# First attention of a two-layer transformer kernel: output projection in four pieces, rest keys' values as four small products

## The chip, the cores and the metric

One core of a Trainium2 chip runs the whole program. The metric is the device time of one execution in microseconds (us), from the first to the last instruction and what lies around it. The engines are TensorE (PE in the profile, with its weight loads as PEld), VectorE (DVE), ScalarE (ACT), GpSimd (POOL) and SyncE (SP), which issues most DMAs. Each engine runs its own instructions in order and waits on semaphores for the others.

## The reference

Four chunks (the batch) of 512 tokens by 128 features go through four residual stages. What matters here is the first, an attention with 16 heads of 64 over 154 context rows of 96 features: 150 ordinary keys, and 4 image keys with a softmax of their own:

```python
x = x + xattn0(layernorm(x), ctx)      # low-rank terms on q, k, v and Wo
x = x + ffn0(layernorm(x))             # 16 routed experts, top 8 by sigmoid score + bias, and one shared expert
x = x + xattn1(layernorm(x), ctx)      # 16 heads of 8, then a two-layer block
x = x + ffn1(layernorm(x))             # 8 experts
# xattn0, per chunk and head:
#   o = softmax(q @ k.T / 8) @ v + softmax(q @ k_img.T / 8) @ v_img ;  out = concat(o) @ Wo + bo
```

## The kernel before

Weights are folded first. Then the first attention runs over the four chunks, b = 0 to 3. `chunks` (L444) writes chunk 0 and chunk 3 out, and runs chunks 1 and 2 as a loop. A chunk has four groups g of four heads, and a group four steps i, so a chunk has sixteen slots (g, i). Every engine walks the same slots in its own order.

In slot (g, i) TensorE first makes the scores of the next slot (`score`, L1066: six products, for two of the four token tiles and one pair of heads), then the value products of the slot if it has any, then turns head i of the group before with four transposes (`turn_head`, L1092; in slot 3 also the rest keys of all four heads), then the slot's other events. VectorE takes the scores' maxima (`scan`, L770), the reciprocals of the denominators (`recip`, L799, in slots 0 and 2), copies turned heads out of PSUM into probs_t and, for the rest keys, probs_rt (`turn_out`, L805), and then the events of the slot before. ScalarE takes the exponentials (L663), four a slot, and then the slot's events. GpSimd multiplies a head by its reciprocals (`norm_head`, L532).

The events of the slots stand in `layer0_slots` (L94). They alternate between two PSUM banks, work[0] and work[1], in the order of that list (`uses_of`, L116), and an event waits until its bank's last user is done. K are the keys of the next group (two events, split into a high part by ScalarE and a low part by VectorE), V0, V1 and VR the values, IM the image scores, XT the turned input of the next chunk, and P the value products. Event Pg.0 in slot (g, 0) and Pg.1 in slot (g, 1) belong to the group two before. Each has two products of a head's 128 main keys (probs_t) by its 64 values, one for each half of the 128 output columns (L1021). A third, with 128 rows and 128 columns, adds the rest keys (L1023). The values of the rest keys stand in v_rem, which holds zeros outside the two heads' own blocks of 32 rows by 64 columns, so one product serves two heads. ScalarE copies a P event's bank into mixed_t (L625).

The rest of a chunk's work falls in the next chunk's slots: WO, the output projection of all four token tiles in one block of 32 products (L1050) in slot (1, 3), added to the tokens by VectorE (L718), which then starts the layer norm; XN, the turned normalized tokens, in (2, 2); GT and GTT, the gate's logits, in (2, 3) and (3, 0), after which VectorE routes (`routing`, L744, a chain of small dependent operations); CT, the turned shares of the experts, in (3, 3). After chunk 3 the same events follow in `LAYER0_END`, the later ones inside the first chunk of the first mixture of experts (`END_TENSOR`, L1191).

Of the kernel before, what the change touches and what calls it, by code (L numbers as in the profile page):

```python
# [25 lines left out]
ALU = mybir.AluOpType  # L26
# [67 lines left out]
def layer0_slots(post, nxt):  # L94

    return {
        (0, 0): ["P0.0", "IM"] * post, (0, 1): ["P0.1"] * post + ["K1.0"], (0, 2): ["K1.1"], (0, 3): [],
        (1, 0): ["P1.0"] if post else ["IM"], (1, 1): ["P1.1"] * post + ["K2.0"], (1, 2): ["K2.1", "V0", "V1"],
        (1, 3): ["VR"] + ["WO"] * post,
        (2, 0): ["P2.0"], (2, 1): ["P2.1", "K3.0"], (2, 2): ["K3.1"] + ["XN"] * post, (2, 3): ["GT"] * post,
        (3, 0): ["P3.0"] + ["K4.0"] * nxt + ["GTT"] * post, (3, 1): ["P3.1"] + ["K4.1"] * nxt,
        (3, 2): ["XT"] * nxt, (3, 3): ["CT"] * post,
    }
# [4 lines left out]
LAYER0_END = ["P0.0", "P0.1", "P1.0", "P1.1", "WO", "XN", "GT", "GTT", "CT"]  # L113
# [20 lines left out]
VEC_MARKS = {(0, 1): 10, (1, 1): 33, (1, 0): 25}  # L134
# [24 lines left out]
def program(nc, a, out):  # L159
# [8 lines left out]
    with stack:  # L168
# [38 lines left out]
        with ExitStack() as l0:  # L207
            xt_cur = [sb(l0, f"xt_cur{n}", [P, SEQ], F32R) for n in range(2)]
            wqk = sb(l0, "wqk", [CD, HEADS, D])
            wv = sb(l0, "wv", [CD, INNER])  # L210
            wv_img = sb(l0, "wv_img", [CD, INNER])
            wo = sb(l0, "wo", [P, PAIRS, D])
            k_img = [sb(l0, f"k_img{n}", [P, BATCH, HEADS, IPA], F32R) for n in range(2)]
            v_rem = sb(l0, "v_rem", [P, GROUPS, 2, 2, DH])
# [6 lines left out]
            mixed_t = sb(l0, "mixed_t", [P, PAIRS, SEQ])  # L221

        with ExitStack() as prep:
            sb(prep, "pad_prep", [P, 2 * SEQ + HEADS * D + 2 * INNER + PAIRS * D + 2 * BATCH * HEADS * IPA + GROUPS * GH * DH
                                  + 2 * NT * GH * RPAD + 2 * 8 * ORG + 2 * GH * NT * ORG])
# [27 lines left out]
        with ExitStack() as f0:  # L253
# [5 lines left out]
            shares0 = sb(f0, "shares0", [P, RING0, 2, SEQ])  # L259
            h0_hi = [sb(f0, f"h0_hi{n}", [P, SEQ], F32R) for n in range(SPLITS)]  # L260
            h0_lo = [sb(f0, f"h0_lo{n}", [P, SEQ], F32R) for n in range(SPLITS)]
            y0_t = sb(f0, "y0_t", [P, SEQ])
# [19 lines left out]
        with ExitStack() as f1:  # L282
# [148 lines left out]
                 for f in ((0, 1), (1, 1), (1, 0))}  # L431
        USES = {f: uses_of(events) for f, events in FORMS.items()}
        FIRST_USES, END_USES = uses_of(LAYER0_FIRST), uses_of(LAYER0_END, LAYER0_END.index("WO") + 1)

        def uses_before(b):

            first, one, each, final = [(*u[1], u[2]) for u in (FIRST_USES, USES[0, 1], USES[1, 1], USES[1, 0])]
            if isinstance(b, int) and b == 0:
                return list(first)
            if isinstance(b, int) and b == BATCH:  # L440
                return [f + o + e * (BATCH - 2) + l for f, o, e, l in zip(first, one, each, final)]
            return [(b - 1) * e + (f + o) for f, o, e in zip(first, one, each)]

        def chunks(eng, body):  # L444

            body(0, 0, 1)
            with eng.Fori(1, BATCH - 1) as b:
                body(b, 1, 1)
            body(BATCH - 1, 1, 0)

# [10 lines left out]
        def place(event):  # L461

            return int(event[1]) % GROUPS, int(event[3])

# [53 lines left out]
        def attention0_pool(pool):  # L518
# [4 lines left out]
            nc.gpsimd.memset(v_rem[:], 0.0).then_inc(pool_const, 1)  # L523
# [25 lines left out]
            pool.wait_ge(pool_const, 4)  # L549
# [4 lines left out]
            def body(b, post, nxt):  # L554
# [9 lines left out]
                for g in range(GROUPS):  # L564
                    for i in range(GH):
                        if (g, i) == (0, 1) and nxt:
                            rstd(pool, var + 1, rstd_in)
                        if (g, i) == (2, 0) and post:
# [6 lines left out]
            chunks(pool, body)  # L575
# [7 lines left out]
        def attention0_scalar(act):  # L583
# [31 lines left out]
            def use(event, b, uses, before):  # L615
# [3 lines left out]
                if event in ("GT", "WO", "IM"):  # L619
                    return  # L620
                act.wait_ge(work_ready[bank], before[bank] + n)
                if kind == "P":

                    g, p = place(event)
                    nc.scalar.activation(mixed_t[:, 2 * ((g + 2) % 4) + p, :], held, ACT.Copy).then_inc(work_free[bank], 1)  # L625
# [8 lines left out]
                elif event == "CT":  # L634
                    settled(act)
                    nc.scalar.activation(row(share_rows, b - 1), held[0:E0, :], ACT.Copy).then_inc(work_free[bank], 1)
# [7 lines left out]
                elif event == "VR":  # L644
                    for i in range(GH):
                        rows = slice(RPAD * i, RPAD * i + RPAD)
                        last = nc.scalar.activation(v_rem[rows, :, i // 2, i % 2, :],
                                                    held[rows, 0:GROUPS * DH].rearrange("p (g d) -> p g d", g=GROUPS), ACT.Copy)
                    last.then_inc(work_free[bank], 1)

            act.wait_ge(pool_const, 4)
# [3 lines left out]
            def body(b, post, nxt):  # L655
                slots, uses, before = layer0_slots(post, nxt), USES[post, nxt], uses_before(b)
                for g in range(GROUPS):
                    for i in range(GH):
# [8 lines left out]
                        if (g, i) == ((0, 2) if post else (1, 2)):  # L667
# [10 lines left out]
            chunks(act, body)  # L678
# [26 lines left out]
        def attention0_vector(dve):  # L705
# [3 lines left out]
            def use(event, b, uses, before, var=None):  # L709
# [4 lines left out]
                if event == "WO":  # L714
                    settled(dve)
                    dve.wait_ge(work_ready[bank], before[bank] + n)
                    dve.wait_ge(x_biased, b)
                    nc.vector.tensor_tensor(tokens(b - 1), held.rearrange("p (t d) -> p t d", t=NT), tokens(b - 1), ALU.add)\  # L718
                        .then_inc(done, 1)
                    settled(dve)  # L720
                    dve.wait_ge(done, before[bank] + n)
                    out_first(b - 1)
# [133 lines left out]
            def body(b, post, nxt):  # L856
# [4 lines left out]
                vec.begin(VEC_FIRST if first else VEC_FIRST + VEC_MARKS[0, 1] + (b - 1) * VEC_MARKS[1, 1])  # L861
                waiting, turns = [], []
                for g in range(GROUPS):
                    for i in range(GH):
# [15 lines left out]
                        if (g, i) == ((1, 3) if first else (0, 3)):  # L880
# [5 lines left out]
                        if post and (g, i) == (2, 1):  # L886
# [5 lines left out]
                assert vec.n == VEC_MARKS[post, nxt], (vec.n, post, nxt)  # L892

            VEC_FIRST = vec.n
            chunks(dve, body)
            vec.begin(VEC_FIRST + VEC_MARKS[0, 1] + (BATCH - 2) * VEC_MARKS[1, 1] + VEC_MARKS[1, 0])
# [11 lines left out]
        def attention0_tensor(pe):  # L908
# [69 lines left out]
            def use(event, b, uses, before):  # L978
# [22 lines left out]
                elif event == "WO":  # L1001
# [9 lines left out]
                elif event == "CT":  # L1011
                    pe.wait_ge(routed, b)
# [4 lines left out]
                if kind == "P":  # L1017
                    group = (g + 2) % 4
                    for h in range(2):
# [3 lines left out]
                    last = nc.tensor.matmul(dst, v_rem[:, group, p, :, :].rearrange("p h d -> p (h d)"), probs_rt[:],  # L1023
                                            start=False, stop=True)
# [22 lines left out]
                elif event == "WO":  # L1047
# [13 lines left out]
                elif event == "CT":  # L1061
# [4 lines left out]
            def score(b, g, i, uses, before):  # L1066

                pair = i // 2
                if i % 2 == 0:
# [4 lines left out]
                    else:  # L1074

                        forms = [FIRST_USES] if isinstance(b, int) and b == 0 else [USES[0, 1], USES[1, 1]]
                        for bank in range(2):
                            later = min(u[1][bank] - max([n for k, n, _ in (u[0][f"K{0 if u is FIRST_USES else 4}.{pair}"], u[0]["XT"])
                                                          if k == bank], default=0) for u in forms)
                            if later < min(u[1][bank] for u in forms):  # L1080
# [49 lines left out]
            chunks(pe, body)  # L1130
# [5 lines left out]
            for event in LAYER0_END[2:5]:  # L1136
# [54 lines left out]
        A_XN, A_GT, A_GTT, A_CT = 3, 6, 8, 11  # L1191
        END_TENSOR = {A_XN: "XN", A_GT: "GT", A_GTT: "GTT", A_CT: "CT"}
        END_SCALAR = {A_XN + 1: "XN", A_GTT + 1: "GTT", A_CT + 1: "CT"}
        END_VECTOR = {1: "LN", A_XN + 1: "XN", A_GT + 1: "GT", A_GTT + 1: "GTT", A_CT + 1: "CT"}
# [8 lines left out]
        def shares0_leave(sp, c):  # L1203

            if c < BATCH - 1:
                bank, n, _ = USES[1, int(c < BATCH - 2)][0]["CT"]
            else:
                bank, n, _ = END_USES[0]["CT"]
            sp.wait_ge(work_free[bank], uses_before(c + 1)[bank] + n)
# [210 lines left out]
        def mixture0_vector(dve, attention0_end, attention1_weights, attention1_first):  # L1420
            attention0_end("WO")
# [1055 lines left out]
```

## Time and profile before

| what | value |
|---|---|
| median of 3 runs | 883.06 us (880.73 to 883.77) |
| profiled execution | 879.58 us, of it the span 877.8 us |
| mean granted TensorE clock | 0.957 of full speed |
| busy in the span: PE, DVE, ACT, POOL | 89%, 68%, 62%, 51% |
| first attention, chunks 1, 2 and 3 | 63.2, 61.6 and 58.5 us |

Times in the trace are in us from the span's start; durations of single instructions in a row's second column. Rows of the timeline name the line, the operation, the written and the read tile, the shape, how many equal instructions stand in the row, and in brackets how long the engine was idle before it and what released it. Products overlap, so the pace is read from start to start.

### The profile page before, as it was taken

Reading aid. Unit: us, or ns where it says so; the run is one execution under the profiler, and the core shown is the slowest. Engines: PE = TensorE matmul, PEld = TensorE weight load, DVE = VectorE, ACT = ScalarE, POOL = GpSimd, SP = SyncE. Lnnn points to the kernel's source line nnn. Section 1 sums busy time; section 2 is a strip of 40 time slices with the busy share of each in tenths; the row PEclk is TensorE's granted clock in tenths of the full one; section 3 lists DMA queues with packets and bytes.
Section 4 is the critical chain, followed back from the end, with each engine's and each line's share of the span. In section 5 each row is a group of like instructions: output and inputs, shape, how many; then the busy total and the mean of one; then the engine's idle time right before and its main releaser. Section 6 shows DMA issues by size and latency. Waiting matters only on the chain.

```text
span 877.8 us, 14688 instructions
## 1 busy us (share of the span) xinstructions
PE 782.6 (89%) x4105; PEld 583.6 (66%) x4105; DVE 593.6 (68%) x1443; ACT 542.7 (62%) x1665; POOL 450.0 (51%) x554
## 2 busy tenths in 40 slices
PE   8999899899998888999987787878877789999997
PEld 7776586677665666777766565555645566878785
DVE  2466657757482774867856777677747985868785
ACT  1366555646553563555558675857556666878785
POOL 1344434444434774656677674755544433645462
PEclk9699999999999998999996999999899998999999
DMA  9500002000000223333520000000000011212120
GB/s 208 184 1 1 1 2 93 6 0 1 1 1 3 73 87 128 116 104 110 196 91 1 1 1 1 0 0 1 1 1 0 1 47 53 73 54 81 36 69 25
DMA packets 18775, 40.67 MB, mean 46 GB/s; under 512 B 2656, under 2 KB 9056, under 8 KB 18336
## 3 DMA queue, kind: packets, MB, share of 16 engines
q1 hardware_dynamic: 16688, 36.81, 12.8%
q10 hardware_dynamic: 2032, 3.20, 1.5%
q8 instruction: 25, 0.41, 0.2%
q14 instruction: 30, 0.25, 0.1%
HBM read 38.76 MB, written 1.25 MB: 46 GB/s over the span
## 4 chain that ended last, share of the span: by engine, by line
PE 49%; DVE 16%; POOL 13%; issue 12%; ACT 6%; DMA 2%; SPq 1%; POOLq 1%; DVEq 0%; ACTq 0%
POOL h_lo L1380 7%; PE psum L484 6%; PE psum L486 5%; PE psum L485 5%; PE psum L1023 4%; PE psum L1021 3%; PE psum L1050 3%; PE psum L2070 3%; POOL probs L1540 3%; PE psum L2071 3%; PE psum L2072 3%; PE psum L1103 3%; DMA x_tok<-in_x 2%; ACT probs L1666 2%; PE psum L1029 1%
## 5 line engine op out<-in xcount | busy, mean ns | idle before, releaser
L1666 ACT ACTIVATE probs<-psum,neg_max 128x154 f32<-128x154 f32 x256 | 96.8, 405 | 41.4 <-DVE neg_max L1745 41.3
L1380 POOL TENSOR_TENSOR h_lo<-h,h_hi 128x512 fp32r<-128x512 f32 x68 | 87.7, 1291 | 51.3 <-ACT h_hi L1323 51.0
L2208 POOL TENSOR_TENSOR h_lo<-h,h_hi 128x512 fp32r<-128x512 f32 x48 | 64.0, 1334 | 71.7 <-ACT h_hi L2159 71.6
L663 ACT ACTIVATE probs<-psum,neg_max 128x150 f32<-128x150 f32 x256 | 94.9, 393 | 8.1 <-DVE neg_max L775 7.9
L2301 DVE TENSOR_TENSOR h<-psum,shares 128x512 f32<-128x512 f32 x96 | 65.3, 688 | 28.6 <-ACT psum L2149 27.6
L2149 ACT ACTIVATE psum<-psum,b_cols 128x512 f32<-128x512 f32 x96 | 63.2, 660 | 14.4 <-PE psum L486 12.2
L535 POOL TENSOR_TENSOR rests<-probs,rden 128x88 f32<-128x88 f32 x64 | 21.4, 334 | 95.7 <-DVE rden L803 95.7
L809 DVE COPY probs_t<-psum 128x512 f32<-128x512 f32 x64 | 43.1, 677 | 37.4 <-PE psum L1103 37.2
L537 POOL TENSOR_TENSOR probs<-probs,rden 128x512 f32<-128x512 f32 x64 | 66.6, 1041 | 0.0
L1540 POOL TENSOR_TENSOR probs<-probs,rden 128x512 f32<-128x512 f32 x64 | 66.6, 1040 | 0.0
L625 ACT ACTIVATE mixed_t<-psum 128x512 f32<-128x512 f32 x32 | 19.1, 597 | 74.1 <-PE psum L1023 74.1
L2159 ACT ACTIVATE h_hi<-h 128x512 fp32r<-128x512 f32 x96 | 59.8, 624 | 6.9 <-DVE h L2301 6.7
L1345 ACT ACTIVATE psum<-psum 128x512 f32<-128x512 f32 x64 | 37.2, 582 | 42.7 <-PE psum L486 42.2
L1447 DVE TENSOR_TENSOR gated<-psum,shares 128x512 f32<-128x512 f32 x64 | 44.0, 687 | 25.5 <-ACT psum L1345 25.1
L484 PE MATMUL psum<-xt_bhi,w_both 128*128 (+1 forms) x136 | 56.9, 419 | 4.5 <-ACT psum L1345 2.5
L1745 DVE TENSOR_REDUCE neg_max<-psum 128x2 f32<-128x308 f32 x128 | 54.7, 469 | 6.5 <-PE psum L1890 6.2
L775 DVE TENSOR_REDUCE neg_max<-psum 128x2 f32<-128x300 f32 x128 | 53.7, 460 | 7.5 <-PE psum L486 5.8
L1323 ACT ACTIVATE h_hi<-h 128x512 fp32r<-128x512 f32 x68 | 42.5, 626 | 26.2 <-DVE h L1452 21.0
L1539 POOL TENSOR_TENSOR rests<-probs,rden 128x104 f32<-128x104 f32 x64 | 23.0, 359 | 67.2 <-DVE rden L1750 66.8
L1666 ACT ACTIVATION_READ_ACCUMULATOR probs<-psum,neg_max 128x1 f32 x256 | 56.9, 222 | 0.0
L1890 PE MATMUL psum<-keys,q 128*128 128x154 f32 (+1 forms) x256 | 49.6, 315 | 8.0 <-ACT probs L1666 6.1
L1756 DVE COPY probs_t<-psum 128x512 f32<-128x512 f32 x64 | 42.8, 673 | 17.9 <-PE psum L1903 17.9
(260 smaller groups left out, 2340.4 us busy)
## 6 DMA issues: line engine op xcount, KB each, us to landing
shares<-share_dram SPq DMA_DIRECT2D x32, 512.0 KB, 3.6
shares<-share_dram SPq DMA_DIRECT2D x24, 256.0 KB, 3.3
raw<-in_w SPq DMA_DIRECT2D x2, 2048.0 KB, 11.2
raw<-in_w SPq DMA_DIRECT2D x1, 3264.0 KB, 12.9
share_first<-share_dram SPq DMA_DIRECT2D x8, 256.0 KB, 3.2
x_tok<-in_x SPq DMA_DIRECT2D x4, 256.0 KB, 15.6
out<-x_tok SPq DMA_DIRECT2D x4, 256.0 KB, 3.0
wq_t<-in_wq_t ACTq DMA_DIRECT2D x1, 512.0 KB, 3.9
```

The source lines that it names most:

```text
L484: nc.tensor.matmul(dst, w[0], x[0], start=True, stop=False)
L537: nc.gpsimd.tensor_tensor(rows[:, :, 0:MAIN], rows[:, :, 0:MAIN], r.to_broadcast([P, NT, MAIN]), ALU.mult)\
L663: last = nc.scalar.activation(probs[g % 2][:, head, t, :], scores0[t][:, h, :], ACT.Exp, bias=neg_max[g % 2][:, head, t:t + 1], accum_out= ...
L775: nc.vector.tensor_reduce(neg_max[g % 2][:, pair, t], scores0[t], AX.X, ALU.max, negate=True)\
L1380: nc.gpsimd.tensor_tensor(h0_lo[e % SPLITS][:], h0[e % 2][:], h0_hi[e % SPLITS][:].bitcast(F32), ALU.subtract)\
L1540: nc.gpsimd.tensor_tensor(rows[:, :, 0:MAIN], rows[:, :, 0:MAIN], r.to_broadcast([P, NT, MAIN]), ALU.mult)\
L1666: last = nc.scalar.activation(probs1[g % 2][:, i, t, :], scores[i % 2][:, t, 0:CTX], ACT.Exp, bias=neg_max[g % 2][:, i, t:t + 1], accum_ou ...
L1745: nc.vector.tensor_reduce(neg_max[g % 2][:, i, t], scores[i % 2][:, t, 0:CTX], AX.X, ALU.max, negate=True)\
L2149: nc.scalar.activation(dst, up1[u % 4], ACT.Gelu_apprx_tanh, bias=b1_cols[:, u:u + 1]).then_inc(gelu_done, 1)
L2159: nc.scalar.activation(h1_hi[u % 4][:], src[:], ACT.Copy).then_inc(h1_hi_done, 1)
L2208: engine.tensor_tensor(h1_lo[u % 4][:], src[u % 4][:], h1_hi[u % 4][:].bitcast(F32), ALU.subtract)\
L2301: nc.vector.tensor_tensor(h1[u % 4][:], act1_held[u % 2], shares1[:, e % RING1, :], ALU.mult).then_inc(h1_done, 1)
```

## The change

- The rest keys' values lie compactly in v_rem, 32 rows by 64 columns for each head. The rest products become four for a whole group, each with 32 rows and 64 columns, and all four are issued in slot (g, 1), behind the main products of Pg.1. Pg.0 only makes its two main products and signals nothing; both banks are signalled in slot (g, 1).
- VR's copy by ScalarE is one activation in place of four.
- WO becomes W0 to W3, one token tile each, in slots (1, 3), (2, 0), (2, 2) and (2, 3). VectorE adds each tile by itself and starts the layer norm after W3. mixed_t gets four more columns of 512, used in turn by odd chunks.
- IM moves from (0, 0) to (0, 2), the image exponential to (1, 0), the image reciprocal to (1, 1). XN moves to (3, 1), GT to (3, 2), GTT to (3, 3), GpSimd's and VectorE's second half of that layer norm to (3, 0) and (3, 1). CT moves by a chunk, to slot (0, 3) two chunks after its own; the last two (CT, CU) fall in the mixture's first chunk.
- All four chunks are written out; the loop is gone. The share buffer of the mixture lies behind other tiles.

```diff
-        (0, 0): ["P0.0", "IM"] * post, (0, 1): ["P0.1"] * post + ["K1.0"], (0, 2): ["K1.1"], (0, 3): [],
+        (0, 0): ["P0.0"] * post, (0, 1): ["P0.1"] * post + ["K1.0"], (0, 2): ["K1.1"] + ["IM"] * post, (0, 3): ["CT"] * late,
         (1, 0): ["P1.0"] if post else ["IM"], (1, 1): ["P1.1"] * post + ["K2.0"], (1, 2): ["K2.1", "V0", "V1"],
-        (1, 3): ["VR"] + ["WO"] * post,
-        (2, 0): ["P2.0"], (2, 1): ["P2.1", "K3.0"], (2, 2): ["K3.1"] + ["XN"] * post, (2, 3): ["GT"] * post,
-        (3, 0): ["P3.0"] + ["K4.0"] * nxt + ["GTT"] * post, (3, 1): ["P3.1"] + ["K4.1"] * nxt,
-        (3, 2): ["XT"] * nxt, (3, 3): ["CT"] * post,
+        (1, 3): ["VR"] + ["W0"] * post,
+        (2, 0): ["W1"] * post + ["P2.0"], (2, 1): ["P2.1", "K3.0"], (2, 2): ["K3.1"] + ["W2"] * post, (2, 3): ["W3"] * post,
+        (3, 0): ["K4.0"] * nxt + ["P3.0"], (3, 1): ["P3.1"] + ["K4.1"] * nxt + ["XN"] * post,
+        (3, 2): ["XT"] * nxt + ["GT"] * post, (3, 3): ["GTT"] * post,
...
-LAYER0_END = ["P0.0", "P0.1", "P1.0", "P1.1", "WO", "XN", "GT", "GTT", "CT"]
+LAYER0_END = ["P0.0", "P0.1", "P1.0", "P1.1", "W0", "W1", "W2", "W3", "CT", "XN", "GT", "GTT", "CU"]
...
-                    last = nc.tensor.matmul(dst, v_rem[:, group, p, :, :].rearrange("p h d -> p (h d)"), probs_rt[:],
-                                            start=False, stop=True)
+                    if p == 0:
+                        return
+                    for pair in range(2):
+                        held = at[f"P{g}.{pair}"][0]
+                        for h in range(2):
+                            rows = slice(RPAD * (2 * pair + h), RPAD * (2 * pair + h) + RPAD)
+                            last = nc.tensor.matmul(work[held][DH * h:DH * h + DH, :], v_rem[rows, group, :],
+                                                    probs_rt[rows, :], start=False, stop=True)
+                        last.then_inc(work_ready[held], 1)
+                    return
...
-                elif event == "WO":
-                    for t in range(NT):
-                        for c in range(PAIRS):
-                            last = nc.tensor.matmul(dst[:, D * t:D * t + D], mixed_t[:, c, P * t:P * t + P], wo[:, c, :],
-                                                    start=c == 0, stop=c == PAIRS - 1)
+                elif kind == "W":
+                    t = int(event[1])
+                    for c in range(PAIRS):
+                        last = nc.tensor.matmul(dst[:, 0:D], mixed_t[:, mixed_at(b - 1, c), P * t:P * t + P], wo[:, c, :],
+                                                start=c == 0, stop=c == PAIRS - 1)
...
-            chunks(pe, body)
+            chunks_each(body)
```

## Rows read from the trace of the kernel before

**Rows 1.** Windows, chunks 1, 2, 3: window, length, busy of PE, PEld, DVE, ACT, POOL, clock.
```profile
83.00:146.20 63.20, 59.33 (x371) 43.26 (x367) 42.36 (x128) 36.61 (x156) 27.24 (x53) 0.97 0.01 2
146.20:207.80 61.60, 57.70 (x372) 42.41 (x371) 42.32 (x128) 36.66 (x156) 27.39 (x53) 1.00 0.09 34
207.80:266.30 58.50, 54.72 (x348) 39.34 (x348) 37.01 (x108) 34.72 (x150) 25.34 (x51) 1.00 0.00 1
```

**Rows 2.** Waits of PE, 45 to 287: who waited for whom, us, times, longest.
```profile
PE psum L1021 <- DVE probs_rt L809: 6.4, 6, 1.7
```

**Rows 3.** Timeline of PE, chunk 0, from P2.1 to P3.0.
```profile
62.37 1.08 PE L1021 MATMUL psum<-probs_t,v_main 128*64 128x512 f32 x4
63.38 1.12 PE L1023 MATMUL psum<-probs_rt,v_rem 128*128 128x512 f32 x2
64.34 0.60 PE L1103 MATMUL psum<-ident,probs 128*128 128x128 f32 x4
...
70.59 1.08 PE L1021 MATMUL psum<-probs_t,v_main 128*64 128x512 f32 x4 [0.71 <-DVE probs_rt L809]
```

**Rows 4.** Timeline of PE, elsewhere: folding of the weights, and the output projection.
```profile
17.33 1.99 PE L932 MATMUL psum<-wq_t,wk_t 64*96 64x128 f32 x32 [1.06 <-DVE wk_t L822]
...
112.15 7.41 PE L1050 MATMUL psum<-wo,mixed_t 128*128 128x128 f32 x64
```

**Rows 5.** Timeline of ACT, the same stretch of chunk 0.
```profile
64.54 0.60 ACT L625 ACTIVATE mixed_t<-psum 128x512 f32<-128x512 f32 x1 [1.26 <-PE psum L1023]
65.49 0.42 ACT L628 ACTIVATE k_st<-psum 128x300 fp32r<-128x300 f32 x1 [0.35 <-PE psum L1029]
65.80 0.38 ACT L663 ACTIVATE probs<-psum,neg_max 128x150 f32<-128x150 f32 x1
...
67.26 0.42 ACT L628 ACTIVATE k_st<-psum 128x300 fp32r<-128x300 f32 x1
```

**Rows 6.** Timeline of DVE, the same stretch.
```profile
65.94 0.47 DVE L735 TENSOR_TENSOR k_st<-psum,k_st 128x300 fp32r<-128x300 f32 x1 [0.28 <-ACT k_st L628]
66.33 0.84 DVE L775 TENSOR_REDUCE neg_max<-psum 128x2 f32<-128x300 f32 x2
67.08 0.68 DVE L809 COPY probs_t<-psum 128x512 f32<-128x512 f32 x1
```

**Rows 7.** Timeline of DVE: routing, the image scores' shift, the layer norm's first half.
```profile
198.44 0.18 DVE L747 TENSOR_SCALAR route<-route 128x64 f32<-128x64 f32 x1
...
201.78 0.84 DVE L775 TENSOR_REDUCE neg_max<-psum 128x2 f32<-128x300 f32 x2
...
211.77 0.42 DVE L783 TENSOR_REDUCE img_max<-psum 128x64 f32<-128x256 f32 x1 [0.65 <-PE psum L486]
...
212.80 0.47 DVE L775 TENSOR_REDUCE neg_max<-psum 128x2 f32<-128x300 f32 x1
```

**Rows 8.** Timeline of PE: where P events of chunk 2 and of the end begin.
```profile
146.22 1.08 PE L1021 MATMUL psum<-probs_t,v_main 128*64 128x512 f32 x4
...
161.02 1.08 PE L1021 MATMUL psum<-probs_t,v_main 128*64 128x512 f32 x4 [1.69 <-DVE probs_rt L809]
...
182.18 1.08 PE L1021 MATMUL psum<-probs_t,v_main 128*64 128x512 f32 x4
...
198.78 1.08 PE L1021 MATMUL psum<-probs_t,v_main 128*64 128x512 f32 x4
...
207.82 1.08 PE L1021 MATMUL psum<-probs_t,v_main 128*64 128x512 f32 x4
...
266.31 1.08 PE L1021 MATMUL psum<-probs_t,v_main 128*64 128x512 f32 x4 [0.77 <-ACT share_rows L636]
...
279.19 7.38 PE L1050 MATMUL psum<-wo,mixed_t 128*128 128x128 f32 x64 [0.78 <-ACT mixed_t L625]
```

**Rows 9.** Windows of 3.4 us in chunk 1: columns as in rows 1.
```profile
95.30:98.70 3.40, 1.72 (x9) 0.66 (x9) 3.40 (x9) 1.58 (x8) 2.31 (x4) 1.00 0.01 2
98.70:102.10 3.40, 3.40 (x10) 2.27 (x11) 2.09 (x5) 1.59 (x8) 1.07 (x5) 0.50 0.00 0
```

More of the change, by code:

```diff
@@ L430, in program @@
         FORMS = {f: sum((layer0_slots(*f)[g, i] for g in range(GROUPS) for i in range(GH)), [])
-                 for f in ((0, 1), (1, 1), (1, 0))}
+                 for f in ((0, 1), (1, 1), (2, 1), (2, 0))}
+        FORM_OF = [(0, 1), (1, 1), (2, 1), (2, 0)]
         USES = {f: uses_of(events) for f, events in FORMS.items()}
-        FIRST_USES, END_USES = uses_of(LAYER0_FIRST), uses_of(LAYER0_END, LAYER0_END.index("WO") + 1)
+        FIRST_USES, END_USES = uses_of(LAYER0_FIRST), uses_of(LAYER0_END, LAYER0_END.index("W3") + 1)
         def uses_before(b):
[L437 to L442, printed above, removed]
+            done = [FIRST_USES] + [USES[FORM_OF[n]] for n in range(b)]
+            return [sum(u[1][bank] for u in done) for bank in range(2)] + [sum(u[2] for u in done)]
         def chunks(eng, body):
@@ L449, in chunks, with chunks_each @@
             body(BATCH - 1, 1, 0)
+        def chunks_each(body):
+            for b in range(BATCH):
+                body(b, *FORM_OF[b])
         def row(x, b):
@@ L463, in place, with mixed_at @@
             return int(event[1]) % GROUPS, int(event[3])
+        def mixed_at(chunk, c):
+            return c if c >= PAIRS // 2 or chunk % 2 == 0 else c + PAIRS
         def pair_keys(g, p, part):
@@ L624, in use @@
                     g, p = place(event)
-                    nc.scalar.activation(mixed_t[:, 2 * ((g + 2) % 4) + p, :], held, ACT.Copy).then_inc(work_free[bank], 1)
+                    at = mixed_at(b if g >= 2 else b - 1, 2 * ((g + 2) % 4) + p)
+                    nc.scalar.activation(mixed_t[:, at, :], held, ACT.Copy).then_inc(work_free[bank], 1)
                 elif kind == "K":
@@ L633, in use @@
                     nc.scalar.activation(row(xt_b[0], b - 1), held, ACT.Copy).then_inc(split_hi, 1)
-                elif event == "CT":
-                    settled(act)
-                    nc.scalar.activation(row(share_rows, b - 1), held[0:E0, :], ACT.Copy).then_inc(work_free[bank], 1)
+                elif event in ("CT", "CU"):
+                    chunk = b - 1 if event == "CU" else b - 2
+                    nc.scalar.activation(row(share_rows, chunk), held[0:E0, :], ACT.Copy).then_inc(work_free[bank], 1)
                 elif event == "GTT":
@@ L644, in use @@
                 elif event == "VR":
[L645 to L648, printed above, removed]
+                    last = nc.scalar.activation(v_rem[:].rearrange("p g d -> p (g d)"), held[:, 0:GROUPS * DH], ACT.Copy)
                     last.then_inc(work_free[bank], 1)
-            act.wait_ge(pool_const, 4)
+            act.wait_ge(pool_const, 3)
             for event in LAYER0_FIRST:
@@ L713, in use @@
                 done = work_free[bank]
-                if event == "WO":
-                    settled(dve)
+                if event[0] == "W":
+                    t = int(event[1])
                     dve.wait_ge(work_ready[bank], before[bank] + n)
                     dve.wait_ge(x_biased, b)
[L718 to L722, printed above, removed]
+                    x = x_tok[:, NT * (b - 1) + t, :]
+                    nc.vector.tensor_tensor(x, held[:, 0:D], x, ALU.add).then_inc(done, 1)
+                    if t == NT - 1:
+                        for e in ("W0", "W1", "W2", "W3"):
+                            other, m, _ = uses[0][e]
+                            dve.wait_ge(work_free[other], before[other] + m)
+                        out_first(b - 1)
                 elif event == "GT":
@@ L891, in body @@
                     use(event, b, uses, before)
[L892 to L896, printed above, removed]
+            chunks_each(body)
             recip(BATCH - 1, GROUPS - 1, 1)
@@ L1000, in use @@
                     pe.wait_ge(ctx_ready, b + 1)
-                elif event == "WO":
+                elif event == "W0":
                     done("P1.1")
@@ L1074, in score @@
                     else:
-                        forms = [FIRST_USES] if isinstance(b, int) and b == 0 else [USES[0, 1], USES[1, 1]]
+                        last = FIRST_USES if b == 0 else USES[FORM_OF[b - 1]]
                         for bank in range(2):
-                            later = min(u[1][bank] - max([n for k, n, _ in (u[0][f"K{0 if u is FIRST_USES else 4}.{pair}"], u[0]["XT"])
-                                                          if k == bank], default=0) for u in forms)
-                            if later < min(u[1][bank] for u in forms):
+                            later = last[1][bank] - max([n for k, n, _ in (last[0][f"K{4 if b else 0}.{pair}"], last[0]["XT"])
+                                                         if k == bank], default=0)
+                            if later < last[1][bank]:
                                 pe.wait_ge(work_free[bank], before[bank] - later)
@@ L1135, in attention0_tensor @@
                 turn_head(BATCH - 1, GROUPS - 1, i)
-            for event in LAYER0_END[2:5]:
+            for event in LAYER0_END[2:8]:
                 use(event, BATCH, END_USES, before)
@@ L1420, in mixture0_vector @@
         def mixture0_vector(dve, attention0_end, attention1_weights, attention1_first):
-            attention0_end("WO")
+            for t in range(NT):
+                attention0_end(f"W{t}")
             xa_first, xa_second = layernorm(dve, xn_out, rstd_out, xa_ready)
```

52 lines of the change are left out of this document (24 added, 28 removed).

## Prediction

> **What bounds the kernel now.** I read the windows by chunk first, because the change touches the first attention alone. In chunks 1 to 3 TensorE is busy for 54.7 to 59.3 us of 58.5 to 63.2, the other engines for 25 to 42 [rows 1]: TensorE is close to the bound, but not by much more than its latencies allow. Next the waits of TensorE: the longest is for VectorE's copy of the turned rest keys, 6.4 us at 6 places, up to 1.7 each [rows 2]. So there are two kinds of stretch. In slots 0 and 1 of a group TensorE has value products and is the bound. From the rest product of Pg.1 to the next group's first P event the chain through ScalarE, VectorE and back is as long as TensorE's own work, and ends last where there are few extra events. The timelines of the engines give the steps of one such stretch, in chunk 0. From Pg.1's rest product (63.38) to the next P (70.59) it took 7.2 us [rows 3].
>
> **Part 1: the rest products.** Two main products take 1.01 us from start to start, one rest product 0.96 [rows 3]. A group has two of the latter, 1.92 us, and there are 16 groups' worth. In place of them come four products of 32 rows by 64 columns with the same 512 columns of data. No row shows that shape. The bounds: all four overlap, 0.96 us for a group (a saving of 0.96); or two and two, 1.92 (no saving); or one by one, 3.84 (a loss of 1.92). Nearest rows: the two main products, on different column halves, take together what one product takes (1.01 against 0.96) [rows 3]; products on two halves of the rows also overlap: 32 records of 128 columns in 1.92 us up to the next work, 60 ns each, where full ones take 7.41 / 64 = 116 ns [rows 4]. I take 0.96: 16 x 0.96 = 15.4 us less work for TensorE.
>
> A rule speaks against that value. The Trainium skill (TensorEngine Tiling (Array Packing), Gotcha 1: PSUM Pressure) says that different row tiles can't use the same PSUM bank at the same time. The two products of a pair here have different rows and the same bank, in different halves of its partitions; by the rule they go in turn, and what that gives is the third rival below. The overlapping products in the trace have either the same rows or different banks, so no row decides it.
>
> **What the saving is taken back by.** Pg.0 is now signalled only when the rest products behind Pg.1 are done. ScalarE takes events in order: behind Pg.0's copy stand the exponentials of slot (g, 1), which before ran while TensorE worked on Pg.1. Count from the start of the rest products. The bank is free to read at 1.16 (64.54 against 63.38); Pg.0's copy ends its turn at 1.7 (0.5 each); four exponentials take 1.46 (65.80 to 67.26) [rows 5], to 3.1; Pg.1's copy to 3.6, the high part of the keys to 4.0, the next exponentials to 5.4, the next keys to 5.8. Before, the keys were done at 2.4 and those exponentials at 3.9. VectorE can't give the reciprocals until 3.2, and in its order behind them: copy to 3.9, low part of the keys (0.4) to 4.45, scan (0.75) to 5.2, copy (0.6 to 0.7) to 5.8, keys to 6.25, scan to 7.0, reciprocal to 7.4, two copies to 8.6 [rows 6]. The next P starts at 8.7. The same count with the old order gives 7.2, as the rows have it [rows 3]. So each such stretch becomes 1.5 us longer where nothing extra fills it, and TensorE also waits at K (bank of Pg.0, 0.45 us), at the next scores (0.5) and in (1, 2) at V1 (0.8).
>
> **Part 2: the spread of WO, and IM.** The work is the same, 7.4 us [rows 4]; four tiles of 1.85. W1 stands in a stretch without waits and only moves. W0, W2 and W3 stand in the longer stretches and fill part of their waits: in (2, 2) and (2, 3) the count is 10.9 against 9.8 of pure work. IM's shift in (0, 3) costs VectorE about 1.0 (211.77 to 212.80) [rows 7] on the chain to P1.0, and the image reciprocal, about as much, leaves it; IM itself fills part of TensorE's wait there (1.69 at 161.02) [rows 8]. VectorE's four small adds, each behind one W, are at most 0.7 together (the one of 512 columns is the bound) and nobody waits for them but the next P, which waits for copies anyhow. VR's one activation gives ScalarE about 1 us back in a slot where it isn't late. Both at nothing.
>
> **Part 3: routing at the end of a chunk.** GTT is now the last event of a chunk, so VectorE routes after its last copies and before the first scan of the next chunk. Routing takes 3.3 us (198.44 to 201.78) [rows 7]. Before it stood in (3, 1), under P3.1. Behind it now: scan (0, 0), ScalarE's exponentials, the scores of (0, 2), P0.1. With P0.0's start as zero, VectorE routes from -0.95 to 2.4, the first half of the scan and two exponentials end at 3.6; TensorE's cover is P0.0, now 1.0 us, and one turned head, 0.44. It waits from 1.45 to 3.65, and 0.3 more for the second half: 2.5 us, at the starts of chunks 2 and 3. At the end of chunk 3 it delays the last reciprocal and GpSimd's two heads, which the shorter P events cover.
>
> **The sum by chunk.** Chunk 2, from one P event to another, before [rows 8] and after: P0.0 to P1.0 14.8 to 16.65 (2.5 of it routing); P1.0 to P2.0 21.2 to 16.1 (three tiles of WO, 5.55, left it; 1.0 saved, 1.5 waits added); P2.0 to P3.1 16.6 to 19.15 (those three tiles came, XN and GT, 1.2, left, 2 x 0.96 saved, waits of some 1.0, and the rest of the old cover is gone); P3.1 to the next P0.0 9.0 to 11.45 (XN, GT and GTT came; XN waits for P3.1's copy until 3.8). Sum 61.6 to 63.35: +1.7. Chunk 1 is the same without the routing, 60.85, against 63.5 before (its window of 63.2 begins 0.3 late [rows 1]), of which 1.6 was a stretch at half clock: -2.6. Chunk 3 58.5 to 58.7: +0.2. Chunk 0 has only groups 2 and 3: twice about 0.9 saved, then +1.5 and +1.0: +0.7. The end, from P0.0 (266.31) to the projection (279.19) [rows 8], 12.9 to 12.8. CT in the mixture's first chunk is one event more there and one less before. The loop is taken at nothing: chunk 3, which was written out before, lasts 3.1 us less than chunk 2 [rows 1], and its missing events (keys, XT, a layer norm) explain that. Together 0.0.
>
> **The clock.** In chunk 1 the granted clock fell to 0.50, the 1.2 GHz level, from 98.7 to 102.1, after 3.4 us in which TensorE was busy for 1.72; it cost about 1.6 us in the next products [rows 9]. After the change there are two new waits of 2.5 us, and those ahead of P1.0 stay. I count one and a half such drops of 1.6 after, where the chunk 1 sum has none left: +2.4. So the profiled execution, 879.6, would become 882.0. The median of the runs shown is 3.5 above that execution; the forecast is 883.06 + 2.4 = **885.4**.
>
> **Rivals.** First, faster: the lateness of ScalarE doesn't carry through, because copies and scans have more slack than my count gives them. Then most of the 15.4 stays, less 5 for routing: 883.1 - 10.4 = 872.7. For it: VectorE and ScalarE are busy for only two thirds of these stretches [rows 1]. Against it: the count with the old order hits the old stretch to 0.1 us. Second, slower, by the clock: each of the waits of 1.7 to 2.5 us (two at routing, three ahead of P1.0) is followed by a stretch at half clock, as the one at 97.5 was [rows 9]; five of 1.6 in place of one and a half add 5.6: 891. It decides from three drops on. Against it: waits of the same length in chunks 2 and 3 had no drop (their windows show 1.00) [rows 1]. Third, the change doesn't do what it says: the products of a pair don't overlap. Then both banks come at least 0.96 later in 16 places and the chain starts later by that: 885.4 + 15.4 = 900.8, and by a third step in a row up to 916. That is where the rule above leads.
>
> **How the numbers follow.** About 0.3% (2.6 us) is what a measurement of this kernel can tell from no change. Chances: the forecast 0.50, faster rival 0.18, clock 0.22, no overlap 0.10. The forecast's own range, with errors of 0.2 to 0.3 us in each of 14 stretches, is 882 to 889; about half of it lies within 0.3%. Faster by over 0.3%: the first rival and a little of the forecast, 0.21. Same: 0.30. Slower: the rest of the forecast, the clock and the third rival, 0.49. The range leaves out the third rival and the far part of the first: 876 to 893.
>
> **What would show it.** Part 1: L1023's four products starting within one product's length. The taken-back part: ScalarE's copy of Pg.0 idle for 2 us and more ahead of it in slot (g, 0), exponentials of (g, 1) behind it, and 8.7 us from rest to next P in chunk 0. Routing: TensorE idle for over 2 us at L484 behind P0.0 of chunks 2 and 3, released by ScalarE's probs. It is wrong if the exponentials of (g, 1) aren't behind Pg.0's copy, or if chunk 2 takes under 60 us.

## The result, and the profile after

The changed kernel takes 888.19 us (median of 11 runs, 885.11 to 890.45) against 881.18 for the kernel before in as many runs: a ratio of 1.0072, 95% interval 1.0047 to 1.0098. It is slower, by 7 us. The profiled execution has a span of 886.5 us.

The windows of chunks 1, 2 and 3, each from its P0.0 to the next one, answer to [rows 1] (columns as there):

```profile
84.14:147.26 63.12, 57.94 (x384) 41.10 (x383) 39.98 (x113) 33.81 (x151) 27.46 (x52) 0.97 0.01 1
147.26:211.39 64.13, 57.32 (x388) 40.53 (x387) 42.82 (x133) 34.69 (x152) 27.45 (x52) 1.00 0.10 34
211.39:272.12 60.73, 56.02 (x365) 37.94 (x364) 37.25 (x109) 33.11 (x149) 25.19 (x50) 0.97 0.01 2
```

Chunks 2 and 3 got longer by 2.5 and 2.2 us, although VectorE, ScalarE and GpSimd have about the same work or less. From P2.0 of chunk 0 to the start of the projection of chunk 3, the first attention takes 225.6 us (59.15 to 284.70) against 220.1 (59.04 to 279.19): 5.4 of the 7 us.

TensorE's timeline of the stretch shown in [rows 3], and then of the start of chunk 3, of the changed kernel (L1023 are the main products, L1031 the rest products):

```profile
61.58 1.08 PE L1023 MATMUL psum<-probs_t,v_main 128*64 128x512 f32 x4
62.59 1.09 PE L1031 MATMUL psum<-probs_rt,v_rem 32*64 32x512 f32 x8
63.61 0.66 PE L1113 MATMUL psum<-ident,probs 128*128 128x128 f32 x4
64.36 0.78 PE L1039 MATMUL psum<-ctx_all,wqk 96*128 96x150 f32 x4
...
71.27 1.08 PE L1023 MATMUL psum<-probs_t,v_main 128*64 128x512 f32 x4 [0.71 <-DVE probs_rt L815]
...
211.40 1.08 PE L1023 MATMUL psum<-probs_t,v_main 128*64 128x512 f32 x4
212.41 0.66 PE L1113 MATMUL psum<-ident,probs 128*128 128x128 f32 x4
214.98 0.38 PE L491 MATMUL psum<-k_st,xt_cur 128*128 128x300 f32 x1 [1.92 <-ACT probs L667]
```

Three things stand here. The four rest products (eight records) overlap: 1.02 us from 62.59 to 63.61, where a group had two of 0.96. The stretch from them to the next P is 8.68 us long (62.59 to 71.27), where it was 7.21 [rows 3]. And chunk 3 starts with a wait for ScalarE's probs that the kernel before didn't have.

ScalarE's timeline of the same stretch of chunk 0, changed kernel, beside [rows 5]:

```profile
63.71 0.60 ACT L632 ACTIVATE mixed_t<-psum 128x512 f32<-128x512 f32 x1 [3.56 <-PE psum L1031]
64.20 0.38 ACT L667 ACTIVATE probs<-psum,neg_max 128x150 f32<-128x150 f32 x1
...
65.65 0.62 ACT L632 ACTIVATE mixed_t<-psum 128x512 f32<-128x512 f32 x1
66.13 0.45 ACT L635 ACTIVATE k_st<-psum 128x300 fp32r<-128x300 f32 x1
```

ScalarE stands idle for 3.56 us ahead of the copy of Pg.0, and only then takes the exponentials of slot (g, 1), the copy of Pg.1 and the keys. VectorE passes it on (its timeline, changed kernel, beside [rows 6]): it waits 3.51 us for those exponentials ahead of its reciprocal, and everything in its queue stands behind that.

```profile
65.81 0.20 DVE L809 RECIPROCAL rden<-den 128x8 f32<-128x8 f32 x1 [3.51 <-ACT probs L667]
65.93 0.64 DVE L815 COPY probs_t<-psum 128x512 f32<-128x512 f32 x1
...
210.14 0.18 DVE L753 TENSOR_SCALAR route<-route 128x64 f32<-128x64 f32 x1
...
213.49 0.84 DVE L781 TENSOR_REDUCE neg_max<-psum 128x2 f32<-128x300 f32 x2
```

The last two rows are the routing at the seam to chunk 3, 3.35 us between the last copy and the first scan.

The waits of TensorE in the first attention, changed kernel (columns as in [rows 2]):

```profile
PE psum L1023 <- DVE probs_rt L815: 5.7, 6, 1.9
PE psum L491 <- ACT probs L667: 3.9, 2, 2.0
PE psum L1065 <- ACT mixed_t L632: 2.7, 3, 1.3
PE psum L1049 <- DVE k_st L741: 2.0, 4, 0.6
PE psum L1113 <- POOL probs L543: 1.3, 2, 0.7
```

The wait for the rest keys' copy is still there, 5.7 us against 6.4 [rows 2]. New are the scores behind the routing (L491), XN behind the copy of P3.1 (L1065), a longer wait of the values for a bank (L1049, 2.0 us where the kernel before had 0.9), and two waits of the turned heads for GpSimd (L1113), at 277.08 and 278.37, at the end of chunk 3.

Last the clock around that seam, two windows of 3.4 us of the changed kernel, beside [rows 9]:

```profile
212.00:215.40 3.40, 1.48 (x11) 0.86 (x7) 3.23 (x16) 1.41 (x8) 0.89 (x2) 1.00 0.00 0
215.40:218.80 3.40, 3.40 (x13) 1.28 (x15) 1.25 (x3) 0.17 (x2) 2.75 (x8) 0.51 0.01 2
```

After a window of 3.4 us with 1.48 us of work on TensorE, the granted clock is at 0.51 in the next one, the 1.2 GHz level.

### The profile page after: what moved, and what is told of

It reads as the page before. It is cut to its first block, busy times and chain, and to the rows that moved or that the text cites. A ratio compares the mean times of both kernels' runs of the same rounds, so it can differ in the third digit from the quotient of the medians.

```text
span 886.5 us, 14374 instructions
## 1 busy us (share of the span) xinstructions
PE 788.4 (89%) x4169; PEld 583.5 (66%) x4169; DVE 595.5 (67%) x1455; ACT 535.0 (60%) x1653; POOL 449.2 (51%) x553
## 3 DMA queue, kind: packets, MB, share of 16 engines
q1 hardware_dynamic: 16688, 36.81, 12.8%
## 4 chain that ended last, share of the span: by engine, by line
PE 48%; DVE 16%; POOL 13%; issue 12%; ACT 9%; POOLq 1%; DVEq 0%; ACTq 0%
POOL h_lo L1388 6%; PE psum L491 6%; PE psum L493 5%; PE psum L492 5%; PE psum L1023 3%; PE psum L1060 3%; ACT probs L667 3%; PE psum L2079 3%; POOL probs L1549 3%; PE psum L2080 3%; PE psum L2081 3%; PE psum L1113 2%; PE psum L1031 2%; PE psum L914 2%; ACT mixed_t L632 2%
## 5 line engine op out<-in xcount | busy, mean ns | idle before, releaser
L491 PE MATMUL psum<-xt_bhi,w_both 128*128 (+1 forms) x136 | 57.0, 419 | 3.2 <-DVE h L1461 1.8
L667 ACT ACTIVATION_READ_ACCUMULATOR probs<-psum,neg_max 128x1 f32 x256 | 59.1, 231 | 0.0
L1899 PE MATMUL psum<-keys,q 128*128 128x154 f32 (+1 forms) x256 | 51.5, 325 | 8.1 <-ACT probs L1675 6.2
L1675 ACT ACTIVATION_READ_ACCUMULATOR probs<-psum,neg_max 128x1 f32 x256 | 56.6, 221 | 0.0
L1765 DVE COPY probs_t<-psum 128x512 f32<-128x512 f32 x64 | 43.0, 676 | 19.6 <-PE psum L1912 19.3
```

What stands on the lines that cost most here:

```text
L491: nc.tensor.matmul(dst, w[0], x[0], start=True, stop=False)
L667: last = nc.scalar.activation(probs[g % 2][:, head, t, :], scores0[t][:, h, :], ACT.Exp, bias=neg_max[g % 2][:, head, t:t + 1], accum_out= ...
L1675: last = nc.scalar.activation(probs1[g % 2][:, i, t, :], scores[i % 2][:, t, 0:CTX], ACT.Exp, bias=neg_max[g % 2][:, i, t:t + 1], accum_ou ...
```

## The experiments

The theory: the small products do save what they should, but Pg.0's late signal blocks ScalarE's queue and lengthens each stretch from rest products to next P by about 1 to 1.5 us, and the routing at a chunk's end costs a wait more. The rival: VectorE's own chain bounds those stretches, and ScalarE's lateness costs nothing.

**Pg.0's copy behind the exponentials.** Only ScalarE's order changes; TensorE's instructions stay as they are. `FIRST_P` holds P0.0, P1.0, P2.0 and P3.0, and `late` starts empty in each chunk.

```diff
...
-                        for event in slots[g, i]:
+                        events = late + [e for e in slots[g, i] if e not in FIRST_P]
+                        late = [e for e in slots[g, i] if e in FIRST_P]
+                        for event in events:
                             use(event, b, uses, before)
```

> The changed kernel, but ScalarE takes Pg.0's copy in slot (g, 1), behind that slot's exponentials and ahead of Pg.1's copy; nothing else moves, TensorE's order is the same. If the late signal costs by holding ScalarE's exponentials back (theory), the stretch from the rest products to the next P shortens by 1.0 to 1.5 us in nearly all of 14 places (chunk 0: 8.7 to about 7.5), and the kernel takes 12 to 16 us less than the changed one: 872 to 876, ratio to before about 0.992. If VectorE's chain bounds those stretches by itself (rival), it stays within 3 us of the changed kernel, 885 to 888.

Measured: 872.83 us, ratio to before 0.9929 (0.9907 to 0.9951). TensorE's timeline of this kernel in chunk 0:

```profile
62.58 1.09 PE L1036 MATMUL psum<-probs_rt,v_rem 32*64 32x512 f32 x8
64.35 0.78 PE L1044 MATMUL psum<-ctx_all,wqk 96*128 96x150 f32 x4
...
70.27 1.08 PE L1028 MATMUL psum<-probs_t,v_main 128*64 128x512 f32 x4 [0.71 <-DVE probs_rt L820]
```

and ScalarE's there:

```profile
63.70 1.08 ACT L632 ACTIVATE mixed_t<-psum 128x512 f32<-128x512 f32 x2 [2.10 <-PE psum L1036]
65.16 0.42 ACT L635 ACTIVATE k_st<-psum 128x300 fp32r<-128x300 f32 x1 [0.38 <-PE psum L1044]
```

Both copies now stand together, the keys start at 65.16 in place of 66.13, and the stretch is 7.69 us (62.58 to 70.27) in place of 8.68. All fourteen stretches in chunks 0 to 3 got shorter, by 0.5 to 1.5 us each and 13.2 us together. The theory stands, the rival falls: moving one copy in ScalarE's order takes back twice the change's loss. TensorE's keys start where they did (64.35, 1.77 after the rest products' start, as in the changed kernel), so ScalarE's order doesn't set that wait; in the kernel's order of events the keys stand behind Pg.0 in its bank.

**Routing in the next chunk's slot (0, 1).** VectorE holds GTT's work back.

```diff
+                        if (g, i) == (0, 1):
+                            for args in deferred:
+                                use(*args)
+                            deferred.clear()
...
-                for event in waiting:
-                    use(event, b, uses, before)
+                deferred.extend((event, b, uses, before) for event in waiting)
...
```

> The changed kernel, but VectorE routes in slot (0, 1) of the next chunk, behind that slot's scan and copy, and at the end behind the last reciprocal, in place of the end of a chunk. Theory: the wait of 2.5 us at the scores of slot (0, 2) in chunks 2 and 3 goes, and the drop of the clock in chunk 3 with it: 5 to 7 us less than the changed kernel, 881 to 883, ratio about 1.001. Rival: the wait only moves to P1.0 or to the shares' transposes in (0, 3): less than 2 us gained.

Measured: 881.17 us, ratio 0.9996 (0.9974 to 1.0018), 7 us under the changed kernel. TensorE's timeline at the start of chunk 3 of this kernel has no wait left:

```profile
208.32 1.08 PE L1029 MATMUL psum<-probs_t,v_main 128*64 128x512 f32 x4
209.33 0.66 PE L1119 MATMUL psum<-ident,probs 128*128 128x128 f32 x4
209.74 0.39 PE L491 MATMUL psum<-k_st,xt_cur 128*128 128x300 f32 x1
```

The theory stands. From P0.0 to the rest products of P0.1 this kernel takes 3.44 us in chunks 1 to 3, the changed one 5.90 in chunk 2 and 7.18 in chunk 3, where the clock fell. The end gained too: from the rest products of P0.1 to P1.0 behind chunk 3 it takes 4.93 us where the changed kernel takes 5.76, and the two waits for GpSimd are gone. In the profiles the first attention is 8.7 us shorter; 1.6 of it is a drop of the clock in chunk 1 that the changed kernel's profile has and this one's doesn't.

**Each P event with its own rest products.** TensorE's work is about what it was before the change, Pg.0 is signalled early.

```diff
-                    if p == 0:
-                        return
-                    for pair in range(2):
-                        held = at[f"P{g}.{pair}"][0]
-                        for h in range(2):
+                    for h in range(2):
+                        rows = slice(RPAD * (2 * p + h), RPAD * (2 * p + h) + RPAD)
+                        last = nc.tensor.matmul(dst[DH * h:DH * h + DH, :], v_rem[rows, group, :],
+                                                probs_rt[rows, :], start=False, stop=True)
...
```

> The changed kernel, but each P event makes and signals its own pair's two rest products, so Pg.0 is signalled in slot (g, 0) as before the change. TensorE then spends 0.96 us more in each of 16 groups (two products side by side take as long as four). Theory: what ScalarE gains outweighs it, since the waits at K go too: 4 to 7 us less than the changed kernel, 881 to 884. Rival (ScalarE's lateness costs nothing): 15 us more, about 903.

Measured: 877.92 us, ratio 0.9961 (0.9935 to 0.9988). TensorE's timeline of this kernel in chunk 0:

```profile
60.24 1.07 PE L1027 MATMUL psum<-probs_rt,v_rem 32*64 32x512 f32 x4
...
63.67 1.07 PE L1027 MATMUL psum<-probs_rt,v_rem 32*64 32x512 f32 x4
...
71.01 1.08 PE L1023 MATMUL psum<-probs_t,v_main 128*64 128x512 f32 x4 [0.71 <-DVE probs_rt L815]
```

The stretch is back at 7.34 us (63.67 to 71.01), near the 7.21 of before [rows 3]. Giving the saving of the small products away entirely makes the changed kernel 10 us faster, more than the 4 to 7 expected. In the profiles it is 8.6 us in the first attention: TensorE's waits for the values' bank fell from 2.0 to 0.7 us and those of XN from 2.7 to nothing, and this profile has no drop of the clock there, where the changed kernel's has two, 2.9 us together. What the change saved on TensorE was less than what the late signal cost.

**Both edits, copy and routing later.**

> The changed kernel with both edits, the copy of Pg.0 and the routing later. Theory: both gains add, 17 to 22 us less than the changed kernel, 866 to 871, ratio to before about 0.985, and the kernel beats both. If one wait takes the place of the other, no more than the larger of the two gains.

Measured: 865.32 us, ratio 0.9830 (0.9804 to 0.9856), and in a second set 865.85, ratio 0.9793 (0.9758 to 0.9829). It beats both kernels: 15.8 us under the one before, 22.9 under the changed one; the single gains, 15.4 and 7.0, add up. Its windows of chunks 1 to 3:

```profile
83.66:141.26 57.60, 54.68 (x384) 39.89 (x383) 40.25 (x111) 35.05 (x154) 27.42 (x53) 1.00 0.01 2
141.26:199.82 58.56, 55.45 (x388) 40.27 (x388) 43.09 (x131) 35.40 (x153) 27.38 (x53) 1.00 0.12 37
199.82:253.97 54.15, 52.32 (x365) 37.14 (x364) 37.42 (x112) 33.19 (x147) 25.09 (x50) 1.00 0.01 2
```

The longest of TensorE's waits that is left in this kernel is the old one:

```profile
PE psum L1034 <- DVE probs_rt L820: 5.3, 6, 1.5
```

The routing isn't quite free in its new place: P0.1's rest products to P1.0 take 10.62 us in chunk 2 and 9.29 in chunk 3, against 9.73 and 8.90 with the copy alone moved.

**The projection in one block again**, in the changed kernel and in the one with both edits.

```diff
-        (1, 3): ["VR"] + ["W0"] * post,
-        (2, 0): ["W1"] * post + ["P2.0"], (2, 1): ["P2.1", "K3.0"], (2, 2): ["K3.1"] + ["W2"] * post, (2, 3): ["W3"] * post,
+        (1, 3): ["VR"] + ["W0", "W1", "W2", "W3"] * post,
+        (2, 0): ["P2.0"], (2, 1): ["P2.1", "K3.0"], (2, 2): ["K3.1"], (2, 3): [],
```

> The changed kernel with the four pieces of the projection all in slot (1, 3), as one block again. Theory (the pieces fill waits of the longer stretches, so the spread is worth something): in each of chunks 1 to 3 the stretch to P2.0 gets 5.55 us longer (12.9 to 18.5), the next P event 1.8 shorter (5.2 to 3.4), and the stretch to P3.0 falls only to the 8.7 of chunk 0, which has no pieces: +1.5 a chunk, 4 to 5 us more than the changed kernel, about 893. Rival (the spread only moves work): within 1.5 us of it.

> The kernel with copy and routing later, and the projection in one block. By the same count from its own stretches: 11.9 to 17.5, 5.2 to 3.4, 10.35 to 7.7: +1.1 a chunk, 3 to 4 us more than that kernel, about 869. Rival: within 1.5 us of it.

Measured: 892.18 us, ratio 1.0114 (1.0072 to 1.0156), 4 us above the changed kernel; and 868.43, ratio 0.9871 (0.9834 to 0.9908), 3.1 above the kernel with both edits. Both intervals overlap those of the kernels compared with, so the differences rest on the traces. TensorE's timeline of chunk 2, the first of the two:

```profile
181.78 7.41 PE L1060 MATMUL psum<-wo,mixed_t 128*128 128x128 f32 x64
...
193.38 1.09 PE L1031 MATMUL psum<-probs_rt,v_rem 32*64 32x512 f32 x8
...
202.07 1.08 PE L1023 MATMUL psum<-probs_t,v_main 128*64 128x512 f32 x4 [0.72 <-DVE probs_rt L815]
```

and the second:

```profile
166.02 7.41 PE L1071 MATMUL psum<-wo,mixed_t 128*128 128x128 f32 x64
...
177.63 1.09 PE L1042 MATMUL psum<-probs_rt,v_rem 32*64 32x512 f32 x8
...
185.34 1.08 PE L1034 MATMUL psum<-probs_t,v_main 128*64 128x512 f32 x4 [0.71 <-DVE probs_rt L820]
```

Without W2 and W3 the stretch to P3.0 is 8.69 and 7.71 us, the length of chunk 0's; with them it was about 10.9 and 10.35 for 3.7 us more work. From P2.0 of chunk 0 to the last projection the block costs 4.2 and 2.8 us (229.7 against 225.6, 207.9 against 205.1), and the three stretches that the pieces move between give the same: 1.4 and 0.9 us a chunk. So the spread helps in both kernels, since its pieces fill waits. It was not tried in the kernel before.

**The loop written out**, in the kernel before, nothing else.

```diff
-            with eng.Fori(1, BATCH - 1) as b:
+            for b in range(1, BATCH - 1):
                 body(b, 1, 1)
```

> The kernel before, its loop over chunks 1 and 2 written out, nothing else. Theory (the loop costs nothing here): within 1.5 us of before, 880 to 883. Rival: waits against registers and the seam cost some 2 us or more, and the time falls to 879 or below.

Measured: 882.23 us, ratio 1.0006 (0.9976 to 1.0036). Its windows of the three chunks:

```profile
83.52:146.53 63.01, 59.09 (x372) 43.48 (x371) 42.55 (x130) 36.93 (x158) 27.41 (x52) 0.97 0.01 1
146.53:209.37 62.84, 58.88 (x372) 42.78 (x371) 42.23 (x128) 36.69 (x156) 27.40 (x52) 0.97 0.09 35
209.37:267.87 58.50, 54.69 (x348) 39.36 (x348) 37.05 (x108) 34.78 (x150) 25.37 (x51) 1.00 0.01 2
```

The rival, 879 or below, did not come. The interval leaves room for some 2 to 3 us either way, so the loop explains no more than that of the result. Here chunk 2 had a drop of the clock as well (0.97), which the kernel before had in chunk 1 only.

**Wide rest products in the kernel with both edits.** What are the small products worth, once the queue isn't in the way? With the wide layout VR's copy is four activations again.

```diff
...
-                        for h in range(2):
-                            rows = slice(RPAD * (2 * pair + h), RPAD * (2 * pair + h) + RPAD)
-                            last = nc.tensor.matmul(work[held][DH * h:DH * h + DH, :], v_rem[rows, group, :],
-                                                    probs_rt[rows, :], start=False, stop=True)
+                        last = nc.tensor.matmul(work[held], v_rem[:, group, pair, :, :].rearrange("p h d -> p (h d)"),
+                                                probs_rt[:], start=False, stop=True)
```

> The kernel with copy and routing later, but the rest products again two of 128 rows by 128 columns for a group, with zeros in v_rem, both behind Pg.1. TensorE has 0.96 us more in each of 16 groups. Theory (with ScalarE and VectorE out of the way TensorE is the bound again, so most of the saving counts): 0.5 us a group where the chain still ends last (keys 0.5 later) up to 0.96 where it doesn't, 8 to 15 us more than that kernel, 873 to 881. Rival (the small products save nothing, their time was hidden): less than 4 us more, under 870.

> The kernel with copy and routing later once more, beside the one with wide rest products: 865, ratio to before about 0.983, and the difference between the two is read on the same chip.

Measured: 874.32 us, ratio 0.9903 (0.9872 to 0.9933), against 865.85 for the kernel with both edits beside it: 8.5 us. TensorE's timeline in chunk 0, the wide products:

```profile
63.45 1.98 PE L1044 MATMUL psum<-probs_rt,v_rem 128*128 128x512 f32 x4
65.28 0.60 PE L1126 MATMUL psum<-ident,probs 128*128 128x128 f32 x4
...
71.54 1.08 PE L1038 MATMUL psum<-probs_t,v_main 128*64 128x512 f32 x4 [0.72 <-DVE probs_rt L824]
```

and the small ones, in the kernel with both edits:

```profile
64.08 1.09 PE L1042 MATMUL psum<-probs_rt,v_rem 32*64 32x512 f32 x8
65.10 0.66 PE L1124 MATMUL psum<-ident,probs 128*128 128x128 f32 x4
...
71.78 1.08 PE L1034 MATMUL psum<-probs_t,v_main 128*64 128x512 f32 x4 [0.70 <-DVE probs_rt L820]
```

Two wide products behind each other take 1.83 us (63.45 to 65.28), four small ones 1.02, so TensorE has 0.81 us less a group and not the 0.96 expected, 13 us in 16 groups. The stretch is 8.09 against 7.70 us: 0.39 of the 0.81 comes through, because the chain behind ScalarE and VectorE still ends last. In the profiled first attention that is 5.4 us (210.5 against 205.1), less than the 8 to 15 expected; the medians say 8.5, the low end of it. The rival, under 4 us, falls by both. Outside that stretch TensorE waits 0.8 us more for VR's copies ahead of chunk 0's P2.0; what else lies between 5.4 and 8.5 stays open. The small products are worth between 0.4 and 0.65 of what they take off TensorE.

## Why the prediction was right, and where it missed

The forecast was 885.4, a little slower, with 0.49 on slower by more than 0.3%; measured were 888.19 and +0.72%. The absolute time lies nearer to the forecast than the change does: the change is +7.0 us against +2.4, but the kernel before came out at 881.18 in eleven runs, 1.9 under the three runs that the forecast started from. That is luck. The forecast's sign hung on its clock term alone, since the sum by chunk stood at 0.0; that sum was too small by about as much as the whole forecast change.

- **Rest products: 0.96 a group.** Measured 1.02, all four overlapping, so 0.90 is saved where 0.96 was counted. The third rival, no overlap within a pair, fell. The Trainium skill's rule (TensorEngine Tiling (Array Packing), Gotcha 1: PSUM Pressure) would have the two products of a pair in turn; here different row tiles wrote one bank in different halves of its partitions side by side, in the kernel with own rest products too: two products in 1.01 us.
- **The late signal.** The count of one stretch, 8.7 us, came out at 8.68, and the wait at the keys, forecast at 0.45, at about 0.3 (the transposes ahead start at 63.61 and take 0.43 to 0.44 from start to start; the keys start at 64.36). The first rival, that ScalarE's lateness doesn't carry through, fell; moving one copy in its queue gave back 15 us. It was the right mechanism at the right size. What the prediction put down for that rival, engines busy for two thirds of these stretches, is read from whole chunks: there VectorE has 0.67 in chunk 1 and ScalarE 0.58 [rows 1].
- **Routing.** Forecast at 2.5 us at each of two seams: the start of chunk 2 takes 5.90 us where it takes 3.44 without the wait, 2.46. At the end of chunk 3 the delay of GpSimd's heads was taken as covered. It was not: the two waits for them are gone where the routing stands later, and the stretch there is 0.83 us shorter.
- **WO, IM.** The stretch with W2 and W3 was forecast at 10.9 and measured at 10.89. VectorE's four adds took 0.29 us each, 1.2 together, and not at most 0.7. VR's single copy was put at nothing; the kernel before waits 0.75 us for VR ahead of chunk 0's P2.0, the changed one doesn't. IM's and CT's new places were not tried by themselves.
- **The loop at nothing.** No difference was found (0.9976 to 1.0036), within some 3 us.
- **The sum by chunk: the step that failed.** Chunk 2 was forecast at 63.35 and came at 64.13, by its four steps 16.62 for 16.65, 16.36 for 16.1, 19.42 for 19.15 and 11.74 for 11.45. The figures that the prediction names for the third step add to 20.0 and not to 19.15; what the last of its terms, the old cover, was put at isn't said. Chunks 1 and 3 without their clock drops came at 61.5 and 59.45 against 60.85 and 58.7; chunk 0 at +1.3 against +0.7; the end at 12.6 against 12.8. In chunk 0 the second stretch grew by 1.28 us where 1.0 was counted (75.57 to 84.14 against 75.44 to 82.73), and group 3's P events saved 0.55 where 0.9 was counted: TensorE waits 0.28 ahead of P3.1 for VectorE's low part of the keys, at three places in all. So the single steps were 0.2 to 0.3 us too small, nearly all in the same direction: 2.6 us in all, where the forecast had 0.0 before the clock.
- **The clock.** Forecast one and a half drops, 2.4 us. There were two, 1.6 (P1.0 to P1.1's rest products in chunk 1, 5.00 for 3.43) and 1.3 (start of chunk 3). The second stands behind the routing's wait, but not each such wait is followed by one. In the profiles of the changed kernel, of the one with only the copy moved and of the one with the projection in one block in it, six starts of chunks 2 and 3 have a wait of about 2.0 us, and four of them a drop; the last of the three kernels has a clock of 0.72 from 153.40 to 156.80, behind one, and 1.00 from 220.40 to 223.80, behind the other. The five profiles with the routing moved have no such wait and no drop at ten starts. With own rest products the wait is about 1.0 us, and there was no drop at two. The second rival, five drops, did not come.
- **The rest of the program.** Outside the stretch from 59.15 to 284.70 the changed kernel's profiled span is 3.4 us longer than the old one's, at the same instructions but for CT. The profiles of the experiments differ there by as much (656.0 to 662.0 us, without order), so it isn't put down to the change; 1.6 us of the 7.0 stay unassigned.

## What to carry to other kernels

When one signal is held back so that products can be issued together, look at what stands behind the waiting instruction in the consumer's queue before you count the saving: here some 14 us of TensorE's work (0.90 in each of 16 groups) were saved at the price of 13 us in fourteen stretches, and moving one copy behind four exponentials took those 13 us back. A chain of small operations belongs where its engine waits anyhow, not at a seam where the next stage hangs on that engine's first instruction. And work that can be cut into pieces fills such waits: the pieces of the projection were worth 3 to 4 us here for no work saved.

## What the runs showed that was not expected

Four products of 32 rows by 64 columns with 512 columns of data took 1.02 us together, about as long as one of 128 by 128 (0.96 [rows 3]), although two of them at a time write the same PSUM bank. And a wait of some 2 us ahead of the scores can cost more than itself. At four of six places a drop of the clock followed. It cost 1.3 us at the start of chunk 3, in the changed kernel's profile (0.51 in the window behind it), and about as much at both seams in the profile of the kernel with the copy moved, here the one to chunk 2:

```profile
139.30:143.60 4.30, 2.31 (x13) 1.12 (x12) 4.01 (x27) 1.20 (x7) 0.67 (x2) 1.00 0.00 0
143.60:147.00 3.40, 3.40 (x13) 1.42 (x12) 1.61 (x4) 1.85 (x11) 3.40 (x10) 0.50 0.02 5
```
